# Graph network layers: more scatters ahead of the pair-row gathers, gathers written out, some one-hots compared in PSUM

**Profiler page.** One profiled execution on the slowest core, in us unless ns is written; L12 is line 12 of the kernel. 1 busy time (PEld: TensorE's weight loads), 2 busy tenths in 40 slices (PEclk: granted clock), 3 DMA queues, 4 the chain that ended last, 5 costly groups with the idle time before them and its releaser, 6 DMA issues.

```text
span 2295.7 us, 44174 instructions
## 1 busy us (share of the span) xinstructions
PE 1808.9 (79%) x11566; PEld 1351.6 (59%) x11567; DVE 1275.0 (56%) x3170; ACT 1279.9 (56%) x2327; POOL 1659.1 (72%) x1707
## 2 busy tenths in 40 slices
PE   1640788888869899999608888888889888998885
PEld 1540455555535555555506777777777777777774
DVE  8999899999973533113404444444444444444444
ACT  3113799999951010000306777767677776767763
POOL 1747777777777777777777777777777777777772
PEclk8555899999989999999557777777777777777775
DMA  9111101111111111111113222223222222222224
GB/s 294 29 33 53 22 21 26 28 28 26 27 39 30 26 30 27 30 26 30 26 51 64 67 64 66 67 65 67 64 66 65 66 66 65 67 64 67 66 65 39
DMA packets 199380, 121.74 MB, mean 53 GB/s; under 512 B 146943, under 2 KB 184687, under 8 KB 199284
## 3 DMA queue, kind: packets, MB, share of 16 engines
q0 software_dynamic: 54416, 72.15, 12.9%
q1 hardware_dynamic: 141652, 47.64, 9.6%
q10 hardware_dynamic: 3216, 0.82, 0.2%
HBM read 89.52 MB, written 30.95 MB: 52 GB/s over the span
## 4 chain that ended last, share of the span: by engine, by line
POOL 61%; issue 31%; DVE 5%; DMA 1%; PE 1%; POOLq 0%; DVEq 0%; ACT 0%
POOL table_e L380 33%; POOL adj L411 26%; DMA adj<-table_q,adj 1%; POOL ecat L395 1%; POOL adj L388 1%; DVE adj L551 1%; DVE adj L507 1%; DVE adj L509 0%; DVE ps L807 0%; DVE adj L452 0%; PE ps L1055 0%; DVE adj L565 0%; DVE last_pair L571 0%; POOLq L415 0%; DVEq L560 0%
## 5 line engine op out<-in xcount | busy, mean ns | idle before, releaser
L380 POOL DMA_INDIRECT table_e<-payload,edge_at x806 | 812.9, 1009 | 293.8 <-issue 245.4
L411 POOL DMA_INDIRECT adj<-table_q,adj x832 | 785.1, 944 | 271.8 <-issue 261.4
L1089 PE MATMUL ps<-arena 128*128 128x416 bf16 (+1 forms) x1960 | 358.4, 338 | 159.1 <-DVE arena L609 95.5
L1275 PE MATMUL ps<-adj 68*128 68x256 f32 x832 | 378.9, 547 | 98.0 <-ACT adj L1000 95.9
L1089 PEld LDWEIGHTS ps<-arena 128*128 128x128 bf16 x1960 | 251.6, 136 | 265.6 <-issue 115.0
L807 DVE TENSOR_TENSOR ps<-ps,adj 128x512 f32<-128x512 f32 x208 | 145.5, 700 | 339.9 <-DMA adj<-table_q,adj 335.6
L1278 PEld LDWEIGHTS ps<-adj 128*128 128x128 bf16 x2496 | 239.9, 124 | 104.4 <-issue 56.1
L1289 PEld LDWEIGHTS ps<-adj 128*128 128x128 f32 x1664 | 271.0, 246 | 38.3 <-issue 34.6
L1289 PE MATMUL ps<-adj 128*128 128x64 f32 x1664 | 279.0, 325 | 11.8 <-DVE adj L828 6.1
L1278 PE MATMUL ps<-adj 128*128 x2496 | 282.1, 267 | 0.0
L609 DVE TENSOR_SCALAR arena<-arena 128x800 bf16<-128x800 int16 x588 | 228.8, 430 | 28.4 <-issue 16.7
(11 more groups left out here) (224 smaller groups left out, 2473.0 us busy)
## 6 DMA issues: line engine op xcount, KB each, us to landing
table_e<-arena SPq DMA_DIRECT2D x1, 14144.0 KB, 47.3
adj<-table_e SPq DMA_DIRECT2D x208, 68.0 KB
payload<-in_edges SPq DMA_DIRECT2D x62, 221.0 KB
adj<-table_q,adj POOLq DMA_INDIRECT x832
table_e<-payload,edge_at POOLq DMA_INDIRECT x806
table_q<-adj SPq DMA_DIRECT2D x6, 256.0 KB, 3.8
arena<-in_x ACTq DMA_DIRECT2D x1, 800.0 KB, 4.9
out_x<-arena SPq DMA_DIRECT2D x1, 448.0 KB
```

The source lines that it names most:

```text
L380: g.indirect_dma_start(out=table_e, out_offset=bass.IndirectOffsetOnAxis(ap=at, axis=0), in_=payload[:, b, c, :], in_offset=None).then_inc ...
L411: g.indirect_dma_start(out=pair_of("gq", k % 2, 512)[:, P * c:P * (c + 1)], out_offset=None, in_=table_q, in_offset=bass.IndirectOffsetOnA ...
L1089: last = mm(adj_acc(b, h), low, oh_mv[:, slot, WIN * lo:WIN * hi], start=start, stop=stop)
L1275: mm(bank(4 + 3 * b)[:, P * c:P * (c + 2)], pair_of("et", b, 2 * P)[0:2 * PAYLOAD, P * (c // 2):P * (c // 2 + 1)], w_edge, start=True, sto ...
```

**Starting point.**

| what | us |
|---|---|
| median of three runs | 2293.09 |
| profiled execution, own time | 2297.53 |
| its span | 2295.7 |
| GpSimd busy | 1659.1 (72%) |
| PE / VectorE / ScalarE busy | 1808.9 / 1275.0 / 1279.9 |
| chain that ended last | GpSimd 61%, issue 31%, VectorE 5% |
| ScalarE waits for the pair rows (L896) | 48.8 |
| its work behind them, L896 and L900 | 10.1 and 7.7 |
| a late one-hot, 128x800, from SBUF (L620) | 0.42 |
| comparison of 128x1024, one side in PSUM (L603) | 0.68 |
| subtraction of 128x8 (L598) | 0.22 |
| adjacency stage, by its one-hots | 242 to 657 |

**Computes.**

```python
edge_index = jnp.stack([src, dst])
h = relu(_layernorm(x)); x = x + L0(h)   # mean of neighbours @ W_l + h @ W_r, plus edge term set per destination
h = relu(_layernorm(x)); x = x + L1(h)   # symmetric normalised sum of neighbours
h = relu(_layernorm(x)); x = x + L2(h)   # three times: mean over neighbours, then a 64x64 product
h = relu(_layernorm(x)); x = x + L3(h)   # gated edge messages:
#   z = concat(h[source], h[target], edge_attr_32)
#   m = sigmoid(z @ W_f + b_f) * softplus(z @ W_s + b_s)
#   segment_sum(m, source), batch norm over the nodes, h + normed
```

**Change tried.** Three edits. `EARLY` goes from 5 to 8, so that eight batches of scatters (104 instead of 65) stand ahead of the pair-row gathers on GpSimd; the four batches behind them are 8 to 11 instead of 5 to 8. The loop around the last layer's gathers is written out, and the increment of the semaphore `s_go`, which nobody waits for, is gone. The 196 late one-hots compare with a copy of the 800 column numbers in PSUM bank 5, which one new instruction writes, in place of those in SBUF; the other one-hots still read SBUF.

```diff
-EARLY = 5
+EARLY = 8
...
+        column_no = bank(5, MOV // 2).bitcast(i16)
+
...
             def gather(i, k):
                 pool.wait_ge(s_pay[k % 4], (i + k // 4) * 16 + 16)
                 pool.wait_ge(s_add, i * 4 + (k + 3))
-                pool.sem_inc(s_go, 1)
                 for c in range(4):
...
-            with pool.Fori(0, FOURS // 4) as i:
-                for k in range(4):
-                    gather(i, k)
-            for k in range(FOURS % 4):
-                gather(FOURS // 4, k)
+            for n in range(FOURS):
+                gather(n // 4, n % 4)
...
+            link(dve.tensor_scalar(bank(5, MOV // 2).bitcast(i32), B["iota"].bitcast(i32), 0, None, ALU.logical_shift_right))
...
             def late_row(first, j, a):
-                dve.tensor_scalar(oh_mv[:, RING + a, :], B["iota"], B["key_mv"][:, chunk_of(first, j * 2 + (STILL + a))],
+                dve.tensor_scalar(oh_mv[:, RING + a, :], column_no, B["key_mv"][:, chunk_of(first, j * 2 + (STILL + a))],
                                   None, ALU.is_equal).then_inc(s_late, 1)
```

**After the run.** Faster: a run takes 1.3% less time than it did.

The changed kernel takes 2263.19 us (median; 2260.98 to 2268.31), the kernel before 2292.77 us beside it. The ratio is 0.987, with a 95% interval of 0.9848 to 0.9892: 29.6 us faster. The profiled execution has a span of 2266.5 us; it was the slowest of its four (2268.31 us), and the profiled execution of before, with 2297.53 us, lay 4.8 us over that kernel's median too.

A forecast was written before the change was run, and what follows sets the result against it. GpSimd was taken to bound the kernel nearly from end to end. Gains of 22 + 6 + 12 = 40 us, less a few for returning waits, gave 2256 us, with 2243 to 2273 us for 8 times in 10.

The forecast's parts named there:

- GpSimd's idle time before the pair rows: GpSimd idle from 138.96 to 160.91 us: three more batches (39 scatters, 49 us) fill it, taking 22 us off the path.
- shorter scatters beside one-hots that read PSUM: Adjacency stage: scatters take 1.06 instead of 0.95 us; if a quarter of that excess goes, 307 scatters gain about 6 us.
- no gaps of a loop between the last layer's gathers: Last layer: 832 gathers at 1.244 us make 1035 us, the stage takes 1054; about 12 us of loop gaps go.
- What bounds the kernel: GpSimd, nearly from end to end: 806 scatters, then 832 gathers, about 1.26 us apiece where undisturbed.
- The later pair rows cost nothing: Pair rows come 28 us later, the adjacency stage starts about 16 us later; hidden by 70 us of waiting engines.
- ten had been allowed: Adjacency stage: with VectorE busy 111 of 120 us, it grows by perhaps 10 us, hidden by the other engines' waiting.
- The one-hots from PSUM: 196 late comparisons of 800 columns take about 0.58 instead of 0.42 us: 31 us more VectorE work in 417 us.
- The rival that an element per cycle would be all PSUM allows: PSUM comparisons take about 1.0 us each, adding over 100 us to a full VectorE; kernel about 2315 us; slower: 0.05.
- the slow side: Layers end near 1240 us, past the scatters, and the kernel takes about 2315 us; chance of slower 0.05.
- the 3 us set aside for waits: Whole kernel: a few us taken off the 40 us gain for waits that come back.

**Why the prediction was right, and where it missed.**

The kernel was forecast at 2256 us (2243 to 2273), 37 us faster; it took 2263.2, 29.6 us faster. The forecast added three gains: GpSimd's idle time before the pair rows filled with scatters (22 us), shorter scatters beside one-hots that read PSUM (6 us), and no gaps of a loop between the last layer's gathers (12 us). The first two came about, and the first is the main cause; the third was wrong and gave nothing.

**What bounds the kernel: right.** GpSimd issues 806 scatters of edge payloads and 832 gathers of the last layer, mostly at about 1.25 us each, and the other engines wait for it at the end of the scatters. The main cause of the gain is its idle time of 22 us before the pair rows (138.96 to 160.91 us; the pair rows are 25 small gathers that have to wait for their row numbers), now filled with scatters. With eight batches ahead and nothing else changed the kernel took 2269.03 us against 2292.61, 23.6 us of the whole; the hole was priced at 22 us, and the first gather of the last layer starts 21.8 us earlier in the trace.

**The later pair rows cost nothing: right.** The pair rows come 28.8 us later; ScalarE's steps behind them and VectorE's product then start the adjacency stage 16 us later (226.44 to 242.22 us), as worked out from the rows. The stage then took 5 us more (418.7 to 423.5 us), where ten had been allowed. Idle time of 75.5 us on PE at the end of the scatters took this up; after the change 21.3 us are left, 20.5 us of the difference from the later layers and 33.9 us from the earlier end of the scatters. That the limit is real was shown by moving all of VectorE's 800-column one-hots to PSUM on top of the change: the stage ended 112 us later, the slack ran out, and the kernel took 2358.13 us, 95 us more than with the full change.

**The one-hots from PSUM: mechanism right, sizes close.** A one-hot (a VectorE comparison of 800 column numbers with a key) takes 0.62 us from PSUM against 0.42 from SBUF; 0.58 was worked out from a comparison of another shape. VectorE's busy time over the execution grew by 32 us, where 31 were priced. The scatters beside the one-hots became shorter, 6 us in the traces (806 us of busy time in two kernels that keep SBUF, 800 with this part alone), and this part alone took 2285.32 us against 2292.61, 7.3 us faster. The term was 6 us, and that it came so near is in part luck: a quarter of the excess that the prediction read (1.06 less 0.95 us) on 307 scatters is 8 us and not 6, and the 1.06 us came from a trace that was slow there; two other kernels with the same one-hots show 1.04 us.

With every such one-hot of VectorE in PSUM the scatters went down to 0.958 us, the time they have beside an idle VectorE (0.957 us for the 50 that start from 1140 to 1202 us in the kernel before), although VectorE was busy for 120.00 of 120 us. The Trainium skill, SBUF — State Buffer, SBUF: two separate sides, says that VectorE in a two-port mode keeps GpSimd out of a shared pair of ports, so that it can't write the descriptors of its DMAs. By that rule, the traces agree in direction: taking the one-hots from SBUF away takes the delay away (1.04 to 0.958 us). The ports themselves show in no trace, so the rule is an explanation here and not a finding. In size a scatter lost 0.08 us on average with eight one-hots from SBUF in every 4.3 us of VectorE's time and 0.055 us with six. The Trainium skill, VectorE: DVE Perf Modes, Why PSUM operands drop a tier, says that an operand in PSUM shuts out the modes that need both SBUF read ports and leaves two elements per cycle at most. The one-hots agree: 0.62 us from PSUM against 0.42 from SBUF. The rival that an element per cycle would be all PSUM allows, about 1 us for 800 columns, which the prediction gave for the slow side, is refuted by the same 0.62 us.

**The gathers written out: wrong.** The prediction set 832 gathers at 1.244 us (1035 us) against the 1054 us that they took, and the failed step is that it put the rest down to gaps at the loop, of which 12 us would go with it. (Its parts, 15 us of issue and 8 us of waiting, also come to 23 us and not to the 19 that are left over.) The gaps exist, but they aren't the loop's: one stop of about 2 us stands behind every 112th gather, with the loop and without it, seven in all and 12.9 us together in the kernel before; and the kernel with only the gathers written out took 2292.58 us against 2292.61. The step rested on a comparison that didn't carry it: the written-out scatters showed no such stops, but they are other DMAs, and none of the 806 is followed by one. A look at where the stops stand would have told it before the run, since a turn of the loop is 16 gathers and 45 of the 52 turns had none. What makes the stops stays open.

**The sum.** 22 + 6 + 12 = 40 us was forecast, less 3; the parts measured alone are 23.6 + 7.3 + 0.0 = 30.9 us, and together they gave 29.6, within the intervals of the four ratios (2 to 5 us each way). That they add fits one chain, GpSimd's, on which the parts act while none shifts the bound to another engine. The forecast gain of 37 us is 7 us more than the 29.6 measured: the 12 us that never were, less the 3 us by which the first two parts beat their price and the 3 us set aside for waits; the last 1 us is the difference between 30.9 and 29.6.

**What to carry to other kernels.**

Where one engine issues small DMAs from end to end, look for the one place where it waits and put independent work of the same queue there; what is delayed by it is free only while its slack, read at the place where the two paths meet, lasts. A vector instruction off the bound may be worth making slower if it slows the bounding engine while it runs, up to the point where its own stage becomes full. Gaps in a loop belong to the loop only if they come at its period, here every 16 gathers and not every 112: count the iterations between them before unrolling.

**What was not expected of the hardware.**

- The last layer's indirect gathers of 128 rows stop for 1.7 to 2.2 us beyond their usual step once in 112, independently of the loop. What happens there was not tried; no row names it, the engine is put down as waiting for nothing (2.10 us of "issue").
- In the traces of the full change and of the kernel with only the gathers written out, TensorE's granted clock stayed at 0.50 (1.2 GHz) for 30 us from the first products of the last layer (from 1172.3 to 1202.7 us and from 1199.8 to 1230.3 us); in the three that keep the loop of the gathers it rose to 2.4 GHz 10 us after them (at 1215.8 us in the kernel before, whose first products start at 1206.0). In the kernel with all of VectorE's 800-column one-hots in PSUM, whose gathers are written out too, it rose after 19 us; there TensorE had been busy at 0.50 until shortly before, where in the other five it had stood idle for 21 to 75 us. Windows of these 20 us of difference, of the kernel with only the gathers written out, then of the one with only the eight batches; the columns are the stretch, its length, the busy time of PE, its weight loads, VectorE, ScalarE and GpSimd, the clock, DMA share and GB/s:

```profile
1209.00:1219.00 10.00, 8.16 (x43) 6.26 (x44) 2.18 (x6) 4.38 (x9) 4.78 (x6) 0.50 0.17 43
1219.00:1229.00 10.00, 8.98 (x46) 7.04 (x45) 4.40 (x12) 7.08 (x14) 7.12 (x8) 0.50 0.27 65
```

```profile
1187.00:1197.00 10.00, 6.74 (x64) 5.19 (x65) 3.67 (x10) 7.23 (x15) 6.24 (x7) 0.99 0.27 61
1197.00:1207.00 10.00, 8.53 (x74) 6.62 (x71) 5.08 (x14) 8.34 (x18) 7.56 (x9) 1.00 0.29 68
```

  It goes with 2.4 of the 3.6 us given back in the gather stage: the first 16 gathers took 24.4 us instead of 21.9, with a wait of 4 us for the first add instead of 2.2. In the medians nothing of it can be told from zero. Whether the code or chance sets the clock there is open: one trace of each kernel is all there is.
